# Flamingo block on one core: row maxima by transposes, a single bias product, and four steps at other slots

## The chip, the cores and the metric

The kernel runs on one core of a Trainium2 chip. The metric is the device time of one launch, in microseconds; lower is better. The core has five engines that run at the same time and meet at semaphores: TensorE (PE, with its weight loads listed apart as PEld), VectorE (DVE), ScalarE (ACT), GpSimd (POOL) and SyncE (SP), which here only issues transfers. Each engine works through its own instructions in the order in which the program has them.

## The reference

```python
x = x + tanh(g_xattn) * attention(layernorm(x), ctx)     # 32 batches of 256 rows of 256
x = x + tanh(g_ffn)   * moe(layernorm(x))                # 8 experts, top 2, limited capacity

# attention: 16 heads of width 16; keys and values: 77 of the context, then the 256 rows
q, k, v = layernorm(x) @ w_qkv.T
attn = softmax(q * scale @ concat(ctx_k, k).T)
out  = (attn @ concat(ctx_v, v)) @ w_proj.T + b_proj
# moe: softmax router, two experts a token, each expert keeps its `cap` largest gates
```

## The kernel before

The program has two stages. The attention stage does the first line of the reference for all 32 batches, and the second norm, the router and the scattering of rows to experts with it. The expert stage does the feed-forward layers, tile by tile. The change touches the attention stage and the constants made at the start.

**Slots.** The attention stage is one pipeline over slots, 16 to a batch, written out by hand: `due(b, h, slot)` says whether a step that belongs at `slot` of some batch falls into position `h` (0 to 15) of the batch now running. A slot below 0 belongs to a later batch, one above 15 to an earlier batch, so at every position h the engines work on several batches. "Slot 9" below means h = 9, whatever batch the step is for. Each engine has its own `body(b)` with a loop over h, and its order within that loop is its order on the chip. The middle batches run in a hardware loop of two batches a turn.

**What TensorE does in a slot** (`body`, line 1002). First `scores`: work that rides on the two score banks (transposing the attention's output back at slots 7, 11, 15 and 3, the router's product at 2, the count at 13), then the two products of a head with its queries in the rows (`pair`), 11 slots before that head is needed. VectorE takes the negative row maxima of each head from `pair` (`negall`, line 1172). Then `turned_scores`: the products of the next head with its keys in the rows, two for the head's own keys (`self_ps`) and one for the context's (`ctx_ps`); ScalarE takes their exponentials straight into `p` (lines 777 and 782). Then `values` at slots 4, 8, 12 and 0 (24 products into `o_ps`, four heads each), and one of the products or transposes that share the bank `misc`: q at 2 and 3, o at 5, k at 6 and 7, the projection at 9 and 10, v at 11 and 13, x at 14, the second norm's rows at 15. Each of these waits until `misc` was emptied by the step before it: by a copy on ScalarE (`take`, line 764), or, after the projection, by the residual on VectorE (line 1256).

**The way of the row maxima.** The maxima of four heads (a group j = 0 to 3) are turned on TensorE at slots 9, 13, 1 and 5 by a float32 product with the identity (line 934), which the chip runs as two products. It stands in `turned_scores` between the self products and the context's product, and one semaphore, `ctx_scored`, tells of both. ScalarE scales them to `negs` in the next slot (line 789). SP stores them to DRAM at slots 11, 15, 3 and 7 (`save_max`, line 512) and loads them back as one more row of the stacked queries at slots 13, 1, 5 and 9 (`max_rows`, line 516). TensorE waits for that row before the self products of heads 0, 4, 8 and 12, which stand at slots 15, 3, 7 and 11 (line 922).

**SP's queue.** All of SP's transfers are issued in the order of its `body` (line 537): in each slot first `max_rows` and `save_max`, then the others. By position h: 15 `save_max` 1 and the stacked q; 0 the stacked k and `store_weights` (768 KB of split expert weights); 1 `max_rows` 1; 2 the context's values; 3 `save_max` 2 and x; 5 `max_rows` 2, `save_q`, the residual's x; 7 `save_max` 3; 9 `max_rows` 3; 10 `save_k`, `load_weights`; 11 `save_max` 0; 12 `store_x1`; 13 `max_rows` 0. `save_q` and `save_k` wait for GpSimd to split q and k into high and low halves.

**VectorE's order.** In a slot `between` is called for four quarters; after quarter 0 comes the bank of the slot before (`scored_bank`, line 1150), with the maxima. The residual stands at slot 11, quarter 2; the second norm's statistics at slot 11, quarter 3, and slot 12, quarter 2.

**Bias.** The projection ends with two products of a one-row `ones16` with the high and the low part of the bias (lines 991 and 992), for each half of the rows.

Of the kernel before, what the change touches and what calls it, by code (L numbers as in the profile page):

```python
# [5 lines left out]
ALU = mybir.AluOpType  # L6
# [3 lines left out]
B, N, C, NC = 32, 256, 256, 77  # L10
H, D = 16, 16
# [36 lines left out]
RESIDUAL, STATS2, NORM2 = (27, 2), ((27, 3), (28, 2)), ((30, 0), (30, 2))  # L48
# [109 lines left out]
def flamingo_block(nc, x, ctx_kT, ctx, g_xattn, g_ffn, wqkvT, wprojT, b_proj, router_w, gate_w, up_w, down_w, out):  # L158
# [7 lines left out]
    with ctx_stack:  # L166
# [29 lines left out]
        braw = sb("braw", [1, 256])  # L196
# [5 lines left out]
        bp = sb("bp", [1, 2, 256], F16)  # L202
# [251 lines left out]
        def _(sp):  # L454
# [77 lines left out]
            sp.dma_start(braw[:], b_proj.rearrange("(a n) -> a n", a=1)).then_inc(s_const, 16)  # L532
# [4 lines left out]
            def body(b):  # L537
                for h in range(H):
                    for j in range(4):
                        if n := due(b, h, 4 * j - 3):  # L540
                            max_rows(n, j)
                        if n := due(b, h, 4 * j - 5):
                            save_max(n, j)
                    if n := due(b, h, -45):
                        load_x(n)
                    if n := due(b, h, -27):
                        save_q(n)
                    if n := due(b, h, -22):
                        save_k(n)
                    if n := due(b, h, -17):  # L550
                        stack(n, qst, q_turn, q_saved, q_stacked)
                    if n := due(b, h, -16):
                        stack(n, kst, k_turn, k_saved, k_stacked)
                    if n := due(b, h, -14):
                        load_ctx_values(n)
                    if n := due(b, h, -6):
                        load_weights(n)
                    if n := due(b, h, 5):
                        load_residual(n)
                    if n := due(b, h, 16):  # L560
                        store_weights(n)
                    if n := due(b, h, 28):
                        store_x1(n)
# [59 lines left out]
        def _(pool):  # L623
# [12 lines left out]
            chain(pool.memset(seen[:], 0.0))  # L636
            chain(pool.memset(va[:], 1.0))
# [122 lines left out]
        def _(act):  # L760
            act.wait_ge(s_const, 208)
# [8 lines left out]
            def body(b):  # L770
                for h in range(H):
# [28 lines left out]
                    if n := due(b, h, USES["v"] + 1):  # L800
                        act.wait_ge(filled, use(n, "v") + 1)
                        wait(act, pv_done, 4 * (n.n - 1))
                        act.copy(v_view(n.par, 0, 2)[:, :, :, 0:D], misc[:].rearrange("p (t h d) -> p t h d", t=2, h=H)).then_inc(emptied, 1)
                    for a, slot in enumerate(OT_SLOT):
                        if n := due(b, h, slot):
                            act.wait_ge(pv_done, 4 * n.n + a + 1)
                            older = (n, BACK_SLOT[a - 2]) if a > 1 else (n.prev(), BACK_SLOT[a + 2])
                            if not (isinstance(n.n, int) and older[0].n < 0):
                                act.wait_ge(scored, bank_use(*slot_of(*older))[0] + 1)
                            act.copy(oTs[:, a % 2 * N:a % 2 * N + N], o_ps[:, a % 2 * N:a % 2 * N + N]).then_inc(ot_out, 1)  # L810
                    if n := due(b, h, USES["o"] + 1):
                        wait(act, o_split, n.n)
                        take(n, "o", oT[:])
# [43 lines left out]
        def _(pe):  # L857
# [56 lines left out]

            def turned_scores(b, h):
# [11 lines left out]
                u = ctx_use(b, h)  # L927
                if u is None:
                    return
                wait(pe, ctx_exp, u)  # L930
                for j, slot in enumerate(NEG_SLOT):
                    if m := due(b, h, slot):
                        pe.wait_ge(maxed, m.n * H + 4 * j + 4)
                        last = mm(ctx_ps[0:8, NEG_AT:NEG_AT + 128], negall[:, 8 * j:8 * j + 8], ident[:], True, True)
                if bs:
                    last = mm(ctx_ps[0:NC, 0:N], kst[rows, n.par, a, c, N:NK], qst[rows, n.par, a, c], True, True)
                last.then_inc(ctx_scored, 1)
# [20 lines left out]
            def step(b, name, halves=(0, 1)):  # L958
# [24 lines left out]
                elif name == "proj":  # L983
                    if halves[0] == 0:
                        pe.wait_ge(o_split, b.n + 1)
                    for t in halves:
                        dst = misc[:, t * 256:t * 256 + 256]
                        for n, (l, s) in enumerate(((oTh, 0), (oTl, 0), (oTh, 1))):
                            for c in (0, 1):
                                mm(dst, l[:, c, t * 128:t * 128 + 128], wp[:, s, c, :], n == 0 and c == 0, False)  # L990
                        mm(dst, ones16[0:1, :], bp[:, 0, :], False, False)
                        last = mm(dst, ones16[0:1, :], bp[:, 1, :], False, True)
# [9 lines left out]
            def body(b):  # L1002
                for h in range(H):
                    scores(b, h)
# [101 lines left out]
        def _(dve):  # L1106
# [19 lines left out]
            dve.wait_ge(s_const, 208)  # L1126
# [4 lines left out]
            link(dve.tensor_copy(bp[:, 0], braw[:]))  # L1131
            dve.tensor_tensor(bp[:, 1], braw[:], bp[:, 0], ALU.subtract).then_inc(s_made, 1)
# [399 lines left out]
```

## Time and profile before

| | us |
|---|---|
| median of 3 runs | 2280.79 |
| lowest and highest | 2276.05, 2286.11 |
| the profiled execution | 2290.55 |
| its span, first to last instruction | 2288.5 |
| attention stage in it, from the first self product of batch 0 | 66.6 to about 1010 |
| expert stage in it, after a stretch of searches and loads | 1085 to 2288.5 |

The page has a line of busy time for each engine, a strip of 40 slices, the chain of work that ended last, and the costliest groups of instructions. A busy PE is one that has a product under way; products overlap, and a product at the lower clock is as busy as one at the full clock. In the timeline a row gives its start, its length, the engine and line, what is written from what, how often in a row, and in brackets how long the engine had been idle and what ended that.

### The profile page before, as it was taken

To read this page: it belongs to the slowest core of one execution; us is meant where nothing else is said; L and a number is where in the kernel's file an instruction comes from. 1 tells how busy PE (TensorE), PEld (TensorE's weight loads), DVE (VectorE), ACT (ScalarE), POOL (GpSimd) and SP (SyncE) were. 2 spreads that over 40 slices of the span, in tenths; PEclk is the share of its full clock that TensorE was granted. 3 is DMA by queue.
4 is the path that set the end of the run, shared out by engine and by line. 5 is a ranking of instruction groups with operands and counts; after the bars stand their busy time and mean duration, and the time that the engine had idled before them with its cause. 6 is when DMAs were issued, how large, how long until landed. Compare 5 with 4: busy or idle time off the path is not lost. (4 is left out here: it accounts for less than half of the span.)

```text
span 2288.5 us, 59957 instructions
## 1 busy us (share of the span) xinstructions
PE 2098.0 (92%) x19217; PEld 1526.6 (67%) x19217; DVE 1447.1 (63%) x4596; ACT 1067.7 (47%) x2812; POOL 842.6 (37%) x933
## 2 busy tenths in 40 slices
PE   2999899899999999994995999999999999999998
PEld 1454445444454545442875888888888888888887
DVE  2577787777777777743884555555555555555554
ACT  0576666666666666641332333333333333333333
POOL 4455566666665666532003121121212121212112
PEclk9899999999999999955998999999999999999999
DMA  3566555555555655515003424242232331415122
GB/s 76 131 163 169 160 162 163 162 158 167 159 165 159 171 169 160 161 56 208 23 15 41 139 37 138 37 139 36 74 101 32 89 85 32 142 32 147 28 37 28
DMA packets 215648, 248.98 MB, mean 109 GB/s; under 512 B 56865, under 2 KB 198946, under 8 KB 215586
## 3 DMA queue, kind: packets, MB, share of 16 engines
q1 hardware_dynamic: 188994, 212.53, 32.1%
q0 software_dynamic: 26592, 35.67, 9.0%
q8 instruction: 34, 0.56, 0.1%
q14 instruction: 28, 0.23, 0.0%
HBM read 326.22 MB, written 101.22 MB: 187 GB/s over the span
## 5 line engine op out<-in xcount | busy, mean ns | idle before, releaser
L859 PE MATMUL pair<-eTh,wb 128*128 128x256 f16 x4544 | 683.6, 273 | 2.5 <-DVE eTl L1383 1.5
L846 ACT ACTIVATE sg<-pair 128x256 f32<-128x256 f32 x568 | 218.2, 384 | 713.4 <-PE pair L859 713.4
L1470 DVE TENSOR_TENSOR h<-sg,pair 128x256 f32<-128x256 f32 x568 | 239.3, 421 | 463.3 <-ACT sg L846 462.4
L1172 DVE TENSOR_REDUCE negall<-pair 128x2 f32<-128x666 f32 x512 | 426.5, 834 | 166.7 <-PE pair L859 165.5
L745 POOL DMA_INDIRECT out<-y,toki x130 | 202.1, 1554 | 837.4 <-DVE y L1393 785.5
L859 PEld LDWEIGHTS pair<-eTh,wb 128*128 128x128 f16 x4544 | 445.6, 99 | 53.8 <-DVE eTl L1383 1.9
L777 ACT ACTIVATE p<-self_ps 128x512 f32<-128x512 f32 x512 | 306.4, 598 | 322.3 <-PE self_ps L859 319.1
L859 PE MATMUL pair<-eTl,wb 128*128 128x256 f16 x2272 | 434.4, 273 | 0.0
L859 PE MATMUL o_ps<-wb,hh 128*128 128x256 f16 x1120 | 229.6, 273 | 22.5 <-DVE hl L1388 22.5
L859 PE MATMUL self_ps<-qst,kst 49*128 49x256 f16 x1024 | 211.8, 289 | 39.4 <-DMA qst<-max_turn 37.1
L859 PE MATMUL pair<-kst,qst 48*128 48x333 f16 x1024 | 243.8, 322 | 2.3 <-DVE negall L1172 2.0
L859 PEld LDWEIGHTS pair<-eTl,wb 128*128 128x128 f16 x2272 | 222.7, 98 | 26.2
L1388 DVE TENSOR_TENSOR hl<-h,hh 128x256 f16<-128x256 f32 x568 | 237.2, 418 | 0.2
L859 PE MATMUL ctx_ps<-wb,hh 128*128 128x256 f16 x1152 | 235.4, 272 | 1.3 <-ACT hh L834 0.7
L834 ACT CAST hh<-h 128x256 f16<-128x256 f32 x568 | 225.5, 397 | 0.2 <-DVE h L1470 0.2
L859 PE MATMUL o_ps<-p,va 128*32 128x256 f32 (+1 forms) x3072 | 220.0, 425 | 0.0
L782 ACT ACTIVATE p<-ctx_ps 77x256 f32<-77x256 f32 x512 | 191.7, 374 | 1.7 <-PE ctx_ps L859 1.3
L859 PE MATMUL ctx_ps<-wb,hl 128*128 128x256 f16 x576 | 156.9, 272 | 0.0
L654 POOL DMA_INDIRECT slots<-row,idx x128 | 131.0, 1023 | 68.9 <-DVE idx L1233 30.8
L859 PE MATMUL o_ps<-wb,hl 128*128 128x256 f16 x560 | 152.8, 273 | 0.0
L859 PE MATMUL ctx_ps<-qst,kst 49*77 49x256 f16 x512 | 151.1, 295 | 0.2
L859 PEld LDWEIGHTS o_ps<-p,va 128*32 128x32 f32 (+1 forms) x3072 | 93.8, 119 | 79.9 <-issue 32.7
(248 smaller groups left out, 3063.2 us busy)
## 6 DMA issues: line engine op xcount, KB each, us to landing
wb<-wsplit SPq DMA_DIRECT2D x73, 3072.0 KB, 11.8
wsplit<-wout SPq DMA_DIRECT2D x32, 768.0 KB, 6.6
xe<-slots SPq DMA_DIRECT2D x72, 260.0 KB, 2.7
kst<-k_turn SPq DMA_DIRECT2D x64, 252.0 KB, 5.2
qst<-q_turn SPq DMA_DIRECT2D x64, 192.0 KB
k_turn<-ks SPq DMA_DIRECT2D x32, 336.0 KB, 2.3
xb<-x SPq DMA_DIRECT2D x32, 256.0 KB, 3.6
q_turn<-qs SPq DMA_DIRECT2D x32, 256.0 KB, 2.2
```

Of the source, the lines that this page charges most:

```text
L654: pool.indirect_dma_start(out=slots[:], out_offset=bass.IndirectOffsetOnAxis(ap=idx[:, b.par, c, t:t + 1], axis=0), in_=row[:, b.par, t], ...
L745: pool.indirect_dma_start(out=out[:], out_offset=bass.IndirectOffsetOnAxis(ap=toki[:, t.par, s:s + 1], axis=0), in_=y[:, t.par, s], in_off ...
L777: act.activation(p[:, s % 8, 0:2].rearrange("p k q -> p (k q)"), self_ps[:], ACT.Exp).then_inc(self_exp, 1)
L782: last = act.activation(p[0:NC, bh[1] % 8, 2], ctx_ps[0:NC, 0:N], ACT.Exp)
L834: act.copy(hh[:, c % 4], h32[:, c % 2]).then_inc(hhi_done, 1)
L846: act.activation(sg[:, c % 2], bank[c % 4 // 2][:, c % 2, 0:TS], ACT.Silu, scale=1.0 / WS).then_inc(silu_done, 1)
L859: return pe.matmul(out_, l, r, start=start, stop=stop, **kw)
L1172: last = dve.tensor_reduce(negall[:, at_:at_ + 2], bank[half][:, :, 0:NK], AX, ALU.max, negate=True)
L1388: dve.tensor_tensor(hl[:, c % 4], h32[:, c % 2], hh[:, c % 4], ALU.subtract).then_inc(hlo_done, 1)
L1470: dve.tensor_tensor(h32[:, c % 2], sg[:, c % 2], bank[c % 4 // 2][:, c % 2, TS:2 * TS], ALU.mult).then_inc(mult_done, 1)
```

## The change

Row maxima: a new function `turn_maxima` runs at the head of slots 9, 13, 1 and 5, before `scores`. It waits for the exponential of the context scores (`ctx_exp`) and for the maxima, and turns `negall` by one transpose into the place that the product had. In `turned_scores` only the self and context products are left.

Bias: `bp` becomes a tile of 128 rows, zero but for row 0 (high part) and row 32 (low part); one product with the full `ones16` replaces two. The bias is loaded twice, `bp` is cleared on GpSimd at the start, and VectorE makes one more copy; the counts of loaded constants become 224.

ScalarE: at slot 6 the copy of o's transpose (`take` of "o") comes ahead of the copy of the attention's output (`oTs`).

VectorE: the residual is asked for at slot 11, quarter 1, and the second norm's statistics at slot 11, quarter 2, and slot 12, quarter 0, which is ahead of `scored_bank`.

SP: `save_q` moves from slot 5 to 8, `save_k` from 10 to 12, `store_weights` from 0 to 4.

```diff
-RESIDUAL, STATS2, NORM2 = (27, 2), ((27, 3), (28, 2)), ((30, 0), (30, 2))
+RESIDUAL, STATS2, NORM2 = (27, 1), ((27, 2), (28, 0)), ((30, 0), (30, 2))
...
-        bp = sb("bp", [1, 2, 256], F16)
+        bp = sb("bp", [128, 256], F16)
...
-                    if n := due(b, h, -27):
+                    if n := due(b, h, -24):
                         save_q(n)
-                    if n := due(b, h, -22):
+                    if n := due(b, h, -20):
                         save_k(n)
...
-                    if n := due(b, h, 16):
+                    if n := due(b, h, 20):
                         store_weights(n)
...
+                    if n := due(b, h, USES["o"] + 1):
+                        wait(act, o_split, n.n)
+                        take(n, "o", oT[:])
                     for a, slot in enumerate(OT_SLOT):
...
-                    if n := due(b, h, USES["o"] + 1):
-                        wait(act, o_split, n.n)
-                        take(n, "o", oT[:])
...
+            def turn_maxima(b, h):
+
+                for j, slot in enumerate(NEG_SLOT):
+                    if n := due(b, h, slot):
+                        u = ctx_use(b, h)
+                        wait(pe, ctx_exp, u)
+                        pe.wait_ge(maxed, n.n * H + 4 * j + 4)
+                        last = pe.transpose(ctx_ps[0:8, NEG_AT:NEG_AT + 128], negall[:, 8 * j:8 * j + 8], ident[:])
+                        if not head_due(b, h, T_LAG):
+                            last.then_inc(ctx_scored, 1)
...
-                u = ctx_use(b, h)
-                if u is None:
-                    return
-                wait(pe, ctx_exp, u)
-                for j, slot in enumerate(NEG_SLOT):
-                    if m := due(b, h, slot):
-                        pe.wait_ge(maxed, m.n * H + 4 * j + 4)
-                        last = mm(ctx_ps[0:8, NEG_AT:NEG_AT + 128], negall[:, 8 * j:8 * j + 8], ident[:], True, True)
-                if bs:
-                    last = mm(ctx_ps[0:NC, 0:N], kst[rows, n.par, a, c, N:NK], qst[rows, n.par, a, c], True, True)
-                last.then_inc(ctx_scored, 1)
+                    u = ctx_use(b, h)
+                    wait(pe, ctx_exp, u)
+                    mm(ctx_ps[0:NC, 0:N], kst[rows, n.par, a, c, N:NK], qst[rows, n.par, a, c], True, True).then_inc(ctx_scored, 1)
...
-                        mm(dst, ones16[0:1, :], bp[:, 0, :], False, False)
-                        last = mm(dst, ones16[0:1, :], bp[:, 1, :], False, True)
+                        last = mm(dst, ones16[:], bp[:], False, True)
...
                 for h in range(H):
+                    turn_maxima(b, h)
                     scores(b, h)
```

## Rows read from the trace of the kernel before

**Rows 1.** Page, part 1: busy time, share of the span, instructions.
```profile
PE 2098.0 (92%) x19217; PEld 1526.6 (67%) x19217; DVE 1447.1 (63%) x4596; ACT 1067.7 (47%) x2812; POOL 842.6 (37%) x933
```
**Rows 2.** By stretch: length, busy PE, PEld, DVE, ACT, POOL, PEclk, DMA share, GB/s.
```profile
66.62:931.21 864.59, 792.06 (x7721) 425.34 (x7721) 650.41 (x1760) 572.70 (x1444) 534.28 (x680) 0.96 0.58 161
784.66:813.41 28.75, 26.30 (x271) 14.50 (x270) 23.18 (x64) 19.76 (x52) 18.95 (x24) 1.00 0.63 170
842.15:873.41 31.26, 29.23 (x271) 15.22 (x270) 22.70 (x64) 19.97 (x52) 19.01 (x24) 0.89 0.54 156
842.15:849.68 7.53, 6.85 (x69) 3.96 (x68) 5.81 (x15) 5.34 (x14) 5.50 (x6) 1.00 0.94 244
849.68:856.51 6.83, 6.56 (x44) 2.58 (x44) 1.71 (x5) 3.08 (x8) 3.27 (x6) 0.50 0.37 116
```
**Rows 3.** Waits from 66.62 to 931.21: us in total, times, longest us.
```profile
PE self_ps L859 <- DMA qst<-max_turn: 35.3, 31, 2.9
...
PE misc L859 <- DVE xr L1256: 16.9, 27, 0.8
...
PE misc L859 <- ACT oT L767: 9.2, 28, 0.3
```
**Rows 4.** Timeline of SP: some issues in slots 10 to 1 of one batch.
```profile
805.28 0.37 SPq L495 DMA_DIRECT2D k_turn<-ks  x1
...
811.29 0.51 SPq L516 DMA_DIRECT2D qst<-max_turn  x1
...
815.29 0.39 SPq L480 DMA_DIRECT2D wsplit<-wout  x1
815.82 0.51 SPq L516 DMA_DIRECT2D qst<-max_turn  x1
```
**Rows 5.** Timeline of PE: slots 1 and 2; the self products of slot 3, twice.
```profile
816.61 0.31 PE L859 MATMUL pair<-kst,qst 48*128 48x333 f16 x1
...
816.99 0.39 PE L859 MATMUL ctx_ps<-ident,negall 128*8 128x128 f32 x2
...
817.54 1.06 PE L859 MATMUL pair<-rout,xn2T 128*128 128x8 f32 x8
818.53 0.31 PE L859 MATMUL pair<-kst,qst 48*128 48x333 f16 x1
...
818.96 0.61 PE L859 MATMUL misc<-xTh,wq 128*128 128x256 f16 x4
...
821.29 0.39 PE L859 MATMUL self_ps<-qst,kst 49*128 49x256 f16 x2 [0.89 <-DMA qst<-max_turn]
...
849.95 0.60 PE L859 MATMUL self_ps<-qst,kst 49*128 49x256 f16 x2 [0.82 <-DMA qst<-max_turn]
```
**Rows 6.** Timeline of PE: the end of slot 10 and slot 11.
```profile
804.93 0.38 PE L859 MATMUL misc<-wp,oTh 128*128 128x256 f16 x2
805.25 0.39 PE L859 MATMUL misc<-bp,ones 1*128 1x256 f16 x2
805.56 0.44 PE L887 MATMUL pair<-ident,oTs 128*128 128x128 f32 x2
805.94 0.31 PE L859 MATMUL pair<-kst,qst 48*128 48x333 f16 x1
...
807.25 0.39 PE L859 MATMUL misc<-wv,xTh 128*128 128x256 f16 x2 [0.81 <-DVE xr L1256]
```
**Rows 7.** Timeline of DVE: its last idle time before the residual, and the residual.
```profile
799.41 0.21 DVE L1164 RECIPROCAL rden<-pair 128x8 f32<-128x8 f32 x1 [0.29 <-PE pair L859]
...
806.46 0.73 DVE L1256 SCALAR_TENSOR_TENSOR xr<-misc,tgx,xr 128x512 f32<-128x512 f32 x1
```
**Rows 8.** Timeline of ACT: two copies of slot 6, one of slot 14.
```profile
797.06 0.34 ACT L810 COPY oTs<-o_ps 128x256 f32<-128x256 f32 x1
797.31 0.57 ACT L767 COPY oT<-misc 128x512 f32<-128x512 f32 x1
...
811.89 0.59 ACT L803 COPY va<-misc 128x512 f32<-128x512 f32 x1 [0.23 <-PE misc L859]
```
**Rows 9.** Timeline of DVE at the start: a copy of the bias.
```profile
26.08 0.28 DVE L1131 CAST bp<-braw 1x256 f16<-1x256 f32 x1
```

More of the change, by code:

```diff
@@ L195, in flamingo_block @@
         praw = sb("praw", [128, 2, 256])
-        braw = sb("braw", [1, 256])
+        braw = sb("braw", [33, 256])
         rout = sb("rout", [128, 2, 8])
@@ L531, in _ @@
                     sp.dma_start(praw[r:r + 32, a // 2], wprojT[c * 128 + a * 32:c * 128 + a * 32 + 32]).then_inc(s_const, 16)
-            sp.dma_start(braw[:], b_proj.rearrange("(a n) -> a n", a=1)).then_inc(s_const, 16)
+            for r in (0, 32):
+                sp.dma_start(braw[r:r + 1], b_proj.rearrange("(a n) -> a n", a=1)).then_inc(s_const, 16)
             sp.dma_start(rout[:], router_w.rearrange("(k p) n -> p k n", p=128)).then_inc(s_const, 16)
@@ L636, in _ @@
             chain(pool.memset(seen[:], 0.0))
+            chain(pool.memset(bp[:], 0.0))
             chain(pool.memset(va[:], 1.0))
@@ L760, in _ @@
         def _(act):
-            act.wait_ge(s_const, 208)
+            act.wait_ge(s_const, 224)
             act.activation(tgx[:], tgx[:], ACT.Tanh).then_inc(s_tanh, 1)
@@ L1125, in _ @@
             dve.tensor_scalar(padrow[:, :, C], slot_num[:], float(T), None, ALU.add).then_inc(s_padrow, 1)
-            dve.wait_ge(s_const, 208)
+            dve.wait_ge(s_const, 224)
             link(dve.tensor_scalar(wraw[:, :, 0:256], wraw[:, :, 0:256], D ** -0.5, None, ALU.mult))
@@ L1130, in _ @@
                 link(dve.tensor_tensor(w[:, 1], src, w[:, 0], ALU.subtract))
-            link(dve.tensor_copy(bp[:, 0], braw[:]))
-            dve.tensor_tensor(bp[:, 1], braw[:], bp[:, 0], ALU.subtract).then_inc(s_made, 1)
+            for r in (0, 32):
+                link(dve.tensor_copy(bp[r:r + 1], braw[r:r + 1]))
+            dve.tensor_tensor(bp[32:33], braw[32:33], bp[32:33], ALU.subtract).then_inc(s_made, 1)
             dve.wait_ge(s_tanh, 2)
```

## Prediction

> **What bounds the kernel now.** The busy line of the page comes first: PE is busy for 92% of the span, DVE for 63% [rows 1]. That hides two things, the clock and the waits inside a batch, so the attention stage has to be read batch by batch. The windows [rows 2] run from the first self product of one batch to that of the next. Two batches take 28.75 and 31.26 us with the same work; the shorter ran at a granted clock of 1.00, the longer at 0.89, since 6.83 us of it, from 849.68 on, ran at 0.50 [rows 2]; PE then stood idle for 0.82 us until 849.95 [rows 5]. Read next, the waits of PE in that stage [rows 3]: 35.3 us for rows of maxima that SP loads back, then 16.9 for the residual and 9.2 for the copy of o. The rest of a batch is products one behind the other, so PE sets the pace, except where one of these holds it.
>
> The largest wait has a visible cause in SP's queue [rows 4]. `max_rows` 1 is issued at 815.82, right behind the 768 KB of `store_weights` at 815.29; its row is in at 821.29, when PE's self products start after 0.89 us of idling [rows 5]. That is 5.5 us for 2 KB.
>
> The residual's wait is of another kind. From 799.41, when DVE last idled, to the residual's end at 807.19 (806.46 + 0.73) it has no gap [rows 7], and PE takes up v at 807.25 after 0.81 us [rows 6]. So from slot 7, where that chain starts, to slot 11 the batch is paced by DVE, and time that PE saves in slots 8 to 10 only makes this wait longer.
>
> **Stores at other slots.** `store_weights` leaves the place in front of `max_rows` 1. What is still ahead of that row are the stacked q and k, 2 x 192 and 2 x 252 KB; at the 244 GB/s of the stretch ahead of slot 3 [rows 2] these 888 KB take 3.6 us, at a batch's mean of 170 5.2, and they are issued between 811.8 and 815.3 [rows 4], so they end at 817 to 819. PE would want the row at about 819.9: idle since 820.40 (821.29 - 0.89), with the two pair products under way before. With the savings below it comes 0.4 us sooner. The slack is half a microsecond to two and a half, so I take 33 of the 35.3 us as gone; the bounds are 0 and 35.3.
>
> The store now stands in slot 4 between `save_max` 2 and `max_rows` 2, with x ahead of it. At 244 GB/s it is in the way for 3.1 us, and x, with 334 KB, for 1.4. The nearest row for a wait that the store makes is slot 3's, 35.3 / 31 = 1.1 us [rows 3]; as much at most I give to slot 7. But `scores` of slot 7 stands ahead of the self products, so DVE's chain starts on time; the wait is covered by the one for the residual, 0.81 us now and about 1.5 after the savings. Without that cover it costs up to 1.1 us a batch.
>
> `save_q`, 384 KB or 2.3 us, now lies between `save_max` 3 and its row, which has until slot 11. `save_k`, 504 KB, joins `store_x1`, 256 KB, ahead of `max_rows` 0: 4.5 us at 170. On the other hand `save_max` 0 no longer stands behind `save_k`, which waits for GpSimd until 805.28, nor are its 2 KB stuck until 811.29 [rows 4]; it can go some 4 us earlier. Row 0 is wanted at 813.41 [rows 2]. No cost, but see the third rival. The waits of SP on GpSimd's splits get shorter, and what stood behind them on SP moves up.
>
> **The clock.** The low level begins beside the wait in slot 3 [rows 2, 5]; if the wait goes, I expect it to go too. The mean of 0.96 over 864.59 us [rows 2] is 2 x 0.04 x 864.59 = 69 us at the low level. Price: 31.26 - 28.75 = 2.51 us for 6.83 us at the low level, or 0.37 us for each, so 25 us in all (0 to 25).
>
> **Maxima.** Slot 1 takes 0.93 us from its first pair product to the next step (816.61 to 817.54), slot 2, without maxima, 0.43 (818.53 to 818.96) [rows 5]: the float32 product costs 0.50 us, since it also pulls the context's product out of its overlap with the others. Two transposes at the head of a slot, the change to the pair products included, take 0.38 (805.56 to 805.94) [rows 6]; one is between half of that and all. I take 0.21, near the half, as most of it goes with the number. So 0.29 us is saved, at four places:
> - slot 1: in full, 32 x 0.29 = 9 us; what follows there on PE waits for nothing near.
> - slot 5: ScalarE's exponential of the self scores starts 0.21 later, behind the transpose, and its copy of o, for which PE waits in slot 6, starts 0.25 earlier by the swap (797.31 - 797.06, [rows 8]). Net 0.04, 1 us. So maxima and swap don't add: they are in one loop. The copy `oTs` ends about 0.5 us later, and PE needs it in slot 7 about a microsecond after.
> - slot 9: 0, paced by DVE.
> - slot 13: PE waits in slot 14 for v's copy, which waits for PE's products for at most 0.23 us (811.89, [rows 8]); ScalarE's work before that copy starts later by the transpose. About half of 0.23 is left, 4 us.
> Together 14 us; bounds 0 and 37 (4 x 32 x 0.29).
>
> The turn now waits for `ctx_exp` ahead of `scores`; queued behind it are the pair products, and DVE for these. In the slot before stand 24 products of `values`, which is longer than ScalarE's two exponentials, so I count nothing. The wait for the maxima is the one that `scores` made anyway.
>
> **Bias.** Two one-row products take 0.31 us (805.25 to 805.56) and a change of rows before them [rows 6]; one full product saves about 0.2, twice a batch, 13 us in all. They lie in slots 9 and 10, ahead of the residual: 0, hidden by DVE's chain; 13 if that cover fails.
>
> **Statistics and start.** In DVE's queue nothing stands between the residual's old and new place, so it runs when it did. The statistics go ahead of one reduction, about 0.25 us later for a bank that PE wants more than a slot later: 0, 0.25 us a batch (8 us) either way at most. At the start DVE makes one more copy like that at 26.08, 0.28 us [rows 9], GpSimd clears a tile and SP loads a row, all before PE's first product: I add 0.6 us.
>
> **Sum.** -33 - 25 - 14 + 0.6 = -71.4 us against the profiled execution, 2290.55 (span 2288.5 and 2.05 around it), gives 2219. That execution is 9.8 us above the median of the runs; taken off the median, 2280.8 - 71.4 = **2209 us**.
>
> **Rivals.**
> 1. *The low clock stays.* PE's wait in slot 11 grows from 0.81 to about 1.5 us (0.29 + 0.2 + 0.2 more), longer than the 0.82 us in slot 3 beside which the clock fell [rows 5]. The 25 us are not won: 2234. For it: the idle time is of that size. Against it: in the batch at 1.00 PE waited 0.81 us in slot 11 without such an effect [rows 2, 6]. The Trainium skill, "TensorE: Matmul & The Clock Gate", Part 4, says that a transpose doesn't count as a busy PE for the full clock; four products become transposes here, so by that rule this rival gains. The trace has twenty transposes a batch already, and the batch at 1.00 holds all of them. Chance 0.18.
> 2. *The wait only moves.* The store in slot 4 holds row 2 beyond its cover. Then 33 and 25 stay lost and the maxima alone are won: 2267. For it: the 5.5 us that row 1 takes behind that store. Chance 0.09.
> 3. *Slower.* Row 0 now comes late in slot 15, where nothing covers it. If `save_max` 0 still landed at 811.29 and row 0 needed 5.5 us as row 1 does, it would come at 816.8, 3.4 us after 813.41: 31 x 3.4 = 105 us, less the 33 and 14 won, no clock won: 2281 + 58 = 2339. It decides from about 1.5 us of lateness. Against it: the earlier issue. Chance 0.05.
> 4. *Part of it fails to come*, as when the transposes cost what the product did or rows 1 are late by half: some 2245. Chance 0.08.
>
> **How the numbers follow.** My forecast has 0.60. Its own range is 2186 (25 more, as part of the 37 and 13 us comes through) to 2224. The range of 8 in 10 takes in the first rival and most of the fourth: 2186 to 2250. About 0.5%, or 11 us, is what a measurement of this kernel tells from no change; below 2269 lie the forecast, rivals 1 and 4 and over half of rival 2: faster 0.87; same 0.07; slower 0.06.
>
> **What would show it.** PE's wait for `max_turn` under 5 us; batches of some 27.3 us at a clock of 1.00; the wait for the residual up to about 1.5 us in slot 11; slot 1 shorter by 0.29. I am wrong if that wait turns up in slot 7 or 15, if the clock still falls beside slot 11, or if DVE's chain from slot 7 stretches, since it then sets the batch.

## The result and the profile after

The changed kernel took 2200.9 us (median of 4 runs, 2188.36 to 2206.5) against 2278.42 us (2273.24 to 2286.11) for the kernel before in the same runs: a ratio of 0.9649, 95% interval 0.9599 to 0.97. The prediction was 2209, with 2186 to 2250 as its range. The profiled execution after took 2188.36 us (span 2186.1), 12.5 us below its median; the one before lay about as far above its own. The comparisons below therefore go by batches and not by the two spans.

The first line of the page answers to [rows 1], the windows to [rows 2] (columns as there): the stretch of 864.59 us, one batch, and one short stretch behind slot 11.

```profile
PE 2010.1 (92%) x19025; PEld 1511.3 (69%) x19025; DVE 1446.5 (66%) x4597; ACT 1055.0 (48%) x2812; POOL 842.9 (39%) x934
```
```profile
66.62:931.21 864.59, 803.08 (x8186) 455.99 (x8187) 702.09 (x1908) 613.12 (x1574) 574.44 (x728) 0.98 0.64 172
748.12:775.54 27.42, 25.53 (x265) 14.61 (x265) 22.85 (x64) 19.51 (x51) 18.91 (x24) 1.00 0.66 178
577.93:581.34 3.41, 3.41 (x36) 1.39 (x34) 3.03 (x10) 0.86 (x2) 0.93 (x2) 0.50 0.22 76
```

PE's share is unchanged at 92%, but the same 864.59 us now hold 8186 products and not 7721. This batch takes 27.42 us; the mean of batches 4 to 28 is 27.40, against 30.06 before. Of those 25 batches 3.4 us ran at a granted clock of 0.50, the third window; before it was 64.8 us.

The waits of PE from 60 to 930 us answer to [rows 3] (us in total, times, longest):

```profile
PE misc L861 <- DVE xr L1262: 35.4, 30, 1.7
PE misc L874 <- ACT va L805: 6.6, 29, 0.2
PE pair L889 <- DVE negall L1178: 5.3, 24, 0.3
PE misc L861 <- ACT oT L769: 4.8, 29, 0.2
...
PE self_ps L861 <- DMA qst<-max_turn: 1.1, 5, 0.3
```

The wait for the rows of maxima fell from 35.3 to 1.1 us. The wait for the residual rose from 16.9 to 35.4, 1.2 a batch. With SP's moves alone, below, it is 21.6, so most of that rise is not what slot 3 gave back: it comes with the time that PE saves in slots 7 to 10.

PE's rows of one batch answer to [rows 5, 6]: slot 1, slot 3, the end of slot 9, and slot 11.

```profile
751.31 0.27 PE L924 MATMUL ctx_ps<-ident,negall 128*8 128x128 f32 x1
751.51 0.31 PE L861 MATMUL pair<-kst,qst 48*128 48x333 f16 x1
...
751.95 1.06 PE L861 MATMUL pair<-rout,xn2T 128*128 128x8 f32 x8
...
754.36 0.45 PE L861 MATMUL pair<-kst,qst 48*128 48x333 f16 x2
754.78 0.39 PE L861 MATMUL self_ps<-qst,kst 49*128 49x256 f16 x2
...
765.51 0.27 PE L861 MATMUL misc<-bp,ones 128*128 128x256 f16 x1
...
767.39 0.43 PE L889 MATMUL pair<-ident,oTs 128*128 128x128 f32 x2 [0.22 <-DVE negall L1178]
...
769.49 0.39 PE L861 MATMUL misc<-wv,xTh 128*128 128x256 f16 x2 [1.23 <-DVE xr L1262]
```

Slot 1 takes 0.20 us for the turn and 0.44 from its pair products to the router, 0.64 where it was 0.93. In slot 3 no wait is marked, but the self products start 0.42 us behind the first pair product, where in other slots they start within 0.2 us of it: row 1 comes just then. SP's rows of the same slots, which answer to [rows 4], show why:

```profile
747.43 0.83 SPq L507 DMA_DIRECT2D qst<-q_turn  x2
...
749.20 0.79 SPq L507 DMA_DIRECT2D kst<-k_turn  x2
750.12 0.50 SPq L516 DMA_DIRECT2D qst<-max_turn  x1
...
754.81 0.38 SPq L480 DMA_DIRECT2D wsplit<-wout  x1
755.81 0.49 SPq L516 DMA_DIRECT2D qst<-max_turn  x1
```

`store_weights` is gone from ahead of row 1 (749.20, 750.12), but the stacked k, 504 KB, is still there, and the row arrives 4.7 us after its issue. By the trace the second load of k landed at 754.66, 0.12 us before the self products started. From the first load of q to that landing the 888 KB of q and k took 7.23 us. In that stretch the DMA engines were busy for 0.92 of the time and moved 153 GB/s, all transfers together:

```profile
747.43:754.66 7.23, 7.21 (x73) 4.46 (x71) 5.97 (x16) 5.89 (x15) 4.50 (x5) 1.00 0.92 153
```

### The profile page after: what moved, and what is told of

Its sections match the earlier page's. It is cut to its first block and busy times, and to the rows that moved or that the text cites. A ratio compares the mean times of both kernels' runs of the same rounds, so it can differ in the third digit from the quotient of the medians.

```text
span 2186.1 us, 59504 instructions
## 1 busy us (share of the span) xinstructions
PE 2010.1 (92%) x19025; PEld 1511.3 (69%) x19025; DVE 1446.5 (66%) x4597; ACT 1055.0 (48%) x2812; POOL 842.9 (39%) x934
## 5 line engine op out<-in xcount | busy, mean ns | idle before, releaser
L861 PE MATMUL pair<-kst,qst 48*128 48x333 f16 x1024 | 235.8, 312 | 2.7 <-DVE negall L1178 2.2
L861 PE MATMUL self_ps<-qst,kst 49*128 49x256 f16 x1024 | 202.0, 278 | 6.2 <-ACT p L779 4.2
L861 PE MATMUL o_ps<-p,va 128*32 128x256 f32 (+1 forms) x3072 | 197.8, 391 | 0.0
L861 PE MATMUL ctx_ps<-qst,kst 49*77 49x256 f16 x512 | 144.8, 283 | 0.6
L861 PEld LDWEIGHTS o_ps<-wb,hh 128*128 128x128 f16 x1120 | 109.3, 98 | 39.6 <-issue 23.6
```

The lines of the kernel that those rows point to most:

```text
L861: return pe.matmul(out_, l, r, start=start, stop=stop, **kw)
```

## The experiments

The runs were made in groups, each with the kernel before beside it; that kernel's median was 2276, 2268, 2270 and 2268 us in the four groups below and 2278 beside the changed kernel. Runs of different groups are therefore compared by their ratios to it and not by their microseconds.

The table is worked out from PE's rows: the time from a slot's first pair product to that of the next slot, as the median over the batches of 5 to 27 without low clock, summed over groups of slots. A batch runs here from slot 11 to the next slot 10. A turn at the head of a slot counts to the slot before it.

| us, slots | before | SP's moves alone | product for the maxima | changed | k behind the row | routing late | split late |
|---|---|---|---|---|---|---|---|
| 11 | 1.70 or 2.07 | 2.02 | 2.49 | 2.49 | 2.49 | 1.87 | 2.17 |
| 12 to 15 | 6.62 | 6.62 | 6.68 | 6.38 | 6.38 | 6.77 | 7.45 |
| 0 and 1 | 3.90 | 3.90 | 3.90 | 3.73 | 3.74 | 3.73 | 3.80 |
| 2 and 3 | 4.06 | 2.62 | 2.61 | 3.03 | 2.62 | 3.05 | 2.61 |
| 4 to 6 | 5.20 | 5.25 | 5.16 | 5.12 | 5.16 | 5.12 | 5.17 |
| 7 to 10 | 7.02 | 7.02 | 6.65 | 6.67 | 6.63 | 6.67 | 6.63 |
| batch | 28.5 or 28.9 | 27.43 | 27.50 | 27.40 | 27.01 | 27.23 | 27.84 |

Slot 11 of the kernel before has two lengths: 1.67 to 1.71 us in the 12 of the batches 5 to 27 in whose slot 3 the clock had fallen, and 2.01 to 2.07 in the 11 others.

### Which of SP's moves

The kernel before with the store alone at its new slot:

```
-                    if n := due(b, h, 16):
+                    if n := due(b, h, 20):
                         store_weights(n)
```

> The kernel before with one edit: the weights' store at slot 4 instead of 0. Theory (the store ahead of row 1 makes the wait, and the wait makes the low clock): PE's wait for rows of maxima falls from 37 us to under 8, the low clock in the attention stage from about 70 us to under 15, time 2278 - 33 - 25 = 2220 (2210 to 2235). Rival A (the cheaper, earlier turning of the maxima is what brings the rows in time): the wait stays at 30 us or more, 2278 (2265 to 2285). Rival B (SP being held by GpSimd's splits of q and k is what makes the rows late): the wait stays as well, 2278.

Measured: 2214.67 us, ratio 0.9725 (0.9691 to 0.9759), about 63 us less than before by the ratio. The prediction's terms for the store, 33 and 25, are 58. PE's waits:

```profile
PE misc L859 <- DVE xr L1256: 21.7, 28, 0.8
...
PE self_ps L859 <- DMA qst<-max_turn: 6.1, 8, 1.7
```

Of the rows' wait 6.1 us is left in eight waits, most of it in the first batches; three of them, 3.6 us, are for row 0 in slot 15. The kernel before with `save_q` and `save_k` moved as well:

```
-                    if n := due(b, h, -27):
+                    if n := due(b, h, -24):
                         save_q(n)
-                    if n := due(b, h, -22):
+                    if n := due(b, h, -20):
                         save_k(n)
```

> The kernel before with SP's three moves and nothing else of the change. Theory (bias, order of copies, statistics and maxima bring next to nothing, the moves of q and k spare the waits of the first batches and of the entry to the hardware loop that the store's move alone left): 2200 (2195 to 2208), as the whole change. Rival (the moves of q and k are worth nothing, the last 14 us below the store's move alone come from bias and copies): 2215 (2209 to 2222).

Measured: 2198.64 us, ratio 0.9673 (0.9633 to 0.9714): the whole gain of the change, within the intervals. Of the wait for the rows 0.2 us is left, in slot 3, and 740 us in the middle ran at a full clock, second line, where the kernel before had 0.96, first line.

```profile
160.00:900.00 740.00, 677.44 (x6631) 364.50 (x6628) 564.21 (x1554) 487.36 (x1229) 468.41 (x594) 0.96 0.58 162
```
```profile
160.00:900.00 740.00, 698.35 (x7241) 387.42 (x7240) 621.16 (x1697) 531.35 (x1349) 506.15 (x642) 1.00 0.65 177
```

### The change without the store's move, and without any of SP's

The changed kernel with `store_weights` back at slot 0:

```
-                    if n := due(b, h, 20):
+                    if n := due(b, h, 16):
                         store_weights(n)
```

> The changed kernel with the weights' store alone back at slot 0; q and k are stored at their new slots. Theory: the wait for row 1 comes back, some 1.1 us a batch or more, 2255 to 2270. Rival B (the stores of q and k did it): 2201 (2190 to 2215), under 8 us of waits.

Measured: 2272.4 us, ratio 0.9978 (0.9954 to 1.0002), a little above the expected 2255 to 2270 and no faster than before; the wait for the rows is back with 32.0 us. The changed kernel with all three of SP's moves undone:

```
-                    if n := due(b, h, -24):
+                    if n := due(b, h, -27):
                         save_q(n)
-                    if n := due(b, h, -20):
+                    if n := due(b, h, -22):
                         save_k(n)
-                    if n := due(b, h, 20):
+                    if n := due(b, h, 16):
                         store_weights(n)
```

> The changed kernel with the three steps of SP back at their old slots; maxima, bias, copy order and statistics as changed. Theory: the wait in slot 3 and the low clock come back, 30 us or more of waits, and only the 14 us of the maxima are won: 2264 (2250 to 2275). Rival A: no wait to speak of, 2201 (2190 to 2215).

Measured: 2288.76 us, ratio 1.0043 (1.0012 to 1.0074), 0.4% slower than before. That missed the expectation of 2264.

```profile
PE self_ps L861 <- DMA qst<-max_turn: 40.3, 30, 2.1
PE misc L861 <- DVE xr L1262: 32.2, 27, 1.4
```
```profile
160.00:900.00 740.00, 661.96 (x6442) 369.73 (x6437) 553.76 (x1538) 478.97 (x1226) 466.77 (x590) 0.94 0.58 162
```

What PE saves by transposes and a shorter bias goes into the two waits: 40.3 us for the rows and 32.2 for the residual, where it was 35.3 and 16.9 [rows 3]. There was also more low clock, 88.7 us in batches 4 to 28 where it was 64.8. The run with the store alone put back has the same 88.7 with a wait for the rows of 32.0, shorter than before; so the length of that wait alone doesn't explain it, and what does stays open. The saving on PE ahead of a row that arrives at a fixed time was worth nothing here, and with the clock a little less than nothing.

### The maxima as a product, as before

The changed kernel with `turn_maxima` taken out and the product back in `turned_scores`, between the self products and the context's:

```
...
+                for j, slot in enumerate(NEG_SLOT):
+                    if m := due(b, h, slot):
+                        pe.wait_ge(maxed, m.n * H + 4 * j + 4)
+                        last = mm(ctx_ps[0:8, NEG_AT:NEG_AT + 128], negall[:, 8 * j:8 * j + 8], ident[:], True, True)
...
-                    turn_maxima(b, h)
```

> The changed kernel with the maxima turned as before, by a product between the self and the context products. Theory (0.29 us is saved at four places, but slot 9 is covered by VectorE's chain and slots 5 and 13 mostly by ScalarE's copies): 14 us are lost, 2215 (2208 to 2225); the wait in slot 11 shrinks by about 0.3 us, slot 1 is longer by 0.29. Rival C (all four places count): 37 us are lost, 2238. Rival A: the wait for the rows comes back as well, 2260.

Measured: 2198.78 us, ratio 0.9667 (0.9632 to 0.9702). That missed 2215: with a ratio of 0.9649 for the changed kernel, the transposes brought nothing that can be measured. The table shows where it went. Against the product, the transposes save 0.30 us in slots 12 to 15, 0.17 in 0 and 1 and 0.04 in 4 to 6. Slots 2 and 3 take 0.42 more. The row of slot 3 doesn't come earlier because PE does.

### Row 1 ahead of the stacked k

If row 1 waits behind the stacked k, the k can be loaded behind it:

```
-                    if n := due(b, h, -16):
+                    if n := due(b, h, -15):
                         stack(n, kst, k_turn, k_saved, k_stacked)
```

> The changed kernel with the stacked k loaded one slot later, behind row 1 of the maxima. Theory G (slot 3 takes 1.61 us where 1.20 would do, since row 1 still comes behind the stacked k, and that is where the time saved on the maxima went): slot 3 falls to about 1.2 us, time 2201 - 12 = 2189 (2182 to 2195). Rival (k then comes too late for the pair products of slot 4, or slot 3 is held by something else): 2201 or more, with a new wait in slot 4.

Measured: 2190.17 us, ratio 0.9638 (0.9599 to 0.9677). Against the changed kernel's 0.9649 that is 2.5 us, well inside the intervals, where 12 were expected; so the time doesn't show the gain, and only the rows do. SP's and PE's:

```profile
743.38 0.50 SPq L516 DMA_DIRECT2D qst<-max_turn  x1
744.31 0.80 SPq L507 DMA_DIRECT2D kst<-k_turn  x2
```
```profile
748.82 0.31 PE L861 MATMUL pair<-kst,qst 48*128 48x333 f16 x1
748.83 0.39 PE L861 MATMUL self_ps<-qst,kst 49*128 49x256 f16 x2
```

The self products of slot 3 start beside the first pair product again, and slots 2 and 3 are back at 2.62 us. The batch is 27.01 us at full clock, 0.39 less: what the transposes save comes through in the slots as soon as the row is there. In batches 4 to 28 the clock was low for 6.8 us instead of 3.4.

### What paces slot 11

The wait for the residual, 1.2 us a batch, is now the largest. VectorE's chain from slot 7 to the residual's end took 7.41 us before in the batches with low clock in slot 3 and about 7.78 in the others, 7.70 to 7.78 with SP's moves alone, and 7.84 in the changed kernel. First, work was taken out of it. The sum `sel` (1.12 us) was made a reduction over one input:

```
-                    dve.tensor_tensor(sel[:], oh[:, 0], oh[:, 1], ALU.add).then_inc(sel_ready, 1)
+                    with nc.allow_low_precision(reason='sums of ones are exact'):
+                        dve.tensor_reduce(sel[:], oh[:].rearrange("p c t e -> p t e c"), AX, ALU.add).then_inc(sel_ready, 1)
```

> The changed kernel with one operation of the router, the sum of two one-hot rows (sel), made by a reduction that reads one tile instead of an addition that reads two. Theory D (VectorE's chain from slot 7 to the residual sets the batch, and sel takes 1.1 us for 16 elements only since GpSimd's subtraction runs beside it): sel falls to about 0.2 us, the chain from 7.84 to 6.95 us, PE's wait in slot 11 from 1.23 to 0.35, the batch from 27.4 to 26.5, time 2201 - 28 = 2173 (2165 to 2182). Rival E (the row in slot 3 or ScalarE's copies set the batch; the wait for the residual would only move): the chain is shorter, the time 2201. Rival F (sel is long whatever it reads): sel stays at 1.1 us, 2201.

Measured: 2191.89 us, ratio 0.9627 (0.9582 to 0.9673), no more than the intervals allow against the changed kernel. `sel` itself fell to 0.19 us, and yet the chain stayed at 7.84: `den` grew from 0.33 to 0.56, the two weights in `row` from 0.13 to 0.80. Then the first norm's statistics (0.97 us in the chain) were put four slots earlier, with x loaded two slots earlier:

```
-STATS1, NORM1 = ((-39, 2), (-38, 2)), ((-36, 2), (-35, 2))
+STATS1, NORM1 = ((-43, 2), (-42, 2)), ((-36, 2), (-35, 2))
...
-                    if n := due(b, h, -45):
+                    if n := due(b, h, -47):
                         load_x(n)
```

> The changed kernel with the first norm's statistics of a coming batch taken at slots 5 and 6, where VectorE idles, instead of 9 and 10, and x loaded two slots sooner for it. Theory D: 0.97 us leave the chain before the residual, the wait in slot 11 falls from 1.23 to about 0.3, the batch from 27.4 to 26.4, time 2201 - 29 = 2172 (2164 to 2182). Rival E: 2201. A third way (x ahead of the second row of maxima makes a new wait in slot 7): the chain is shorter but the wait for max_turn rises by over 10 us.

Measured: 2196.08 us, ratio 0.9666 (0.9627 to 0.9705). The chain took 7.83 us though 0.97 us had left it; the weights in `row` now took 0.95. Neither of these two gave the 2173 and 2172 us that were expected: later small operations grew by about what was taken out. The rows of the changed kernel show with what it lines up, first VectorE's, then GpSimd's (start, duration):

```profile
762.62 0.55 DVE L1214 TENSOR_TENSOR oh<-best_at,iota 128x32 f32<-128x32 uint32 x1
...
763.28 1.12 DVE L1218 TENSOR_TENSOR sel<-oh 128x16 f16<-128x16 f32 x1
...
767.33 0.13 DVE L1225 TENSOR_TENSOR row<-best,den 128x4 f32<-128x4 f32 x1
767.50 0.51 DVE L1227 TENSOR_TENSOR ohp<-oh,row 128x32 f32<-128x32 f32 x1
767.93 0.84 DVE L1178 TENSOR_REDUCE negall<-pair 128x2 f32<-128x666 f32 x1
768.69 0.73 DVE L1262 SCALAR_TENSOR_TENSOR xr<-misc,tgx,xr 128x512 f32<-128x512 f32 x1
```
```profile
762.52 0.61 POOL L661 CAST wout<-wst 128x512 f16<-128x512 f32 x1
763.20 1.17 POOL L663 TENSOR_TENSOR wout<-wst,wout 128x512 f16<-128x512 f32 x1
...
767.36 0.60 POOL L661 CAST wout<-wst 128x512 f16<-128x512 f32 x1
```

`oh` ends at 763.17 and GpSimd's cast at 763.13; `sel` at 764.40 and the subtraction at 764.37; `ohp` at 768.01 and the second cast at 767.96. Each of these small operations of VectorE takes two inputs from the state buffer, and each ends when the GpSimd operation beside it ends, however little it has to do. That is so in all 27 batches from 150 to 900 us: `oh`, `sel` and `ohp` end 0.03 to 0.05 us behind GpSimd. GpSimd's casts of 512 columns take 0.60 to 0.64 us in that stretch and its subtractions 1.15 to 1.17, with and without such a neighbour, so it is VectorE that is held. The maxima, which read a score bank, run through beside GpSimd at their 0.84 us. The Trainium skill, "SBUF — State Buffer", section "SBUF: two separate sides", states such a rule: VectorE and GpSimd share one pair of ports, which an operation holds to its end, and a VectorE operation with two inputs in the state buffer needs that pair when the GpSimd operation reads the state buffer. The trace agrees: the three ends lie within 0.05 us of GpSimd's. The next four runs put it to the test: theory P in the expectations is that GpSimd holds VectorE, rival Q that VectorE's own work paces the chain.

Two of these runs take one side each. The last routing steps go behind the residual, with GpSimd left alone:

```
-... (42, 0), (42, 2), (43, 0), (43, 2),
+... (42, 0), (43, 1), (43, 2), (43, 3),
```

> The changed kernel with the last three steps of the routing in front of slot 12 (the weights' quotient written to row, ohp, gall) moved behind the residual; their readers come later still. Theory P: what holds VectorE's chain from slot 7 to the residual is GpSimd's queue. From slot 6 on GpSimd runs without a pause, and VectorE's small products that read two tiles end when the GpSimd operation beside them ends: ohp ended with GpSimd's last cast to wout at 768.01 against 767.96 in the changed kernel, and at 710.56 against 710.50 and 714.96 against 714.92 in two variants. By P, with row and ohp behind the residual, the last slot's maxima start behind the aggregate of the statistics, at about 767.4 in that batch and not at 767.93, and the residual ends 0.4 to 0.6 us earlier. A batch gets as much shorter at most: 31 x 0.5 = 15 us, some 2186; the wait for xr falls from 1.2 to about 0.7 us. Rival Q, the chain is paced by what VectorE itself has to do: the three steps take 0.13 + 0.51 us beside a wait of nothing, so the same 0.5 us would come; P and Q differ in where the 0.5 us goes: by P another small product with two inputs ahead of the residual (den or sel) gets longer if GpSimd is still busy. Rival R, the chain is held by something else (PE's scores, the arrival of a row): the chain stays at 7.8 us and the time at 2200.

Measured: 2181.53 us, ratio 0.9613 (0.956 to 0.9666), the lowest of this study, though its interval overlaps the changed kernel's. The chain fell to 7.22 us, the wait for the residual to 0.60 a batch; 0.38 came back as a new wait for `o` in slot 12. P and Q both allow this. The other run moves no step of VectorE, only a split of the weights on GpSimd:

```
-W_SCALE, W_SPLIT = (1, 5, 9), (2, 6, 10)
+W_SCALE, W_SPLIT = (1, 5, 9), (2, 6, 13)
```

> The changed kernel with the third third of GpSimd's split of the expert weights in slot 13 and not in slot 10; no step of VectorE is moved. Theory P (GpSimd's queue holds the small products of VectorE): GpSimd's cast to wout at 767.36 (0.60 us) and its subtraction at 768.04 (1.15) no longer stand beside ohp, which then ends with the subtraction of k's split, at about 767.4, or takes its bare time of about 0.2 us; the residual ends 0.3 to 0.5 us earlier, the time falls by 31 x 0.3 to 0.5, 9 to 15 us, to some 2188. The split beside slot 13 may in turn lengthen one of VectorE's products there, where PE waits for nothing, so it costs at most 0.1 us a batch. Rival Q (VectorE's own work paces the chain, GpSimd doesn't matter): the chain stays at 7.8 us and the time within 4 us of the changed kernel's 2200.

Measured: 2210.1 us, ratio 0.9724 (0.9678 to 0.9769). The mechanism came as P has it, the time did not. VectorE's and GpSimd's rows:

```profile
778.22 0.19 DVE L1227 TENSOR_TENSOR ohp<-oh,row 128x32 f32<-128x32 f32 x1
...
783.53 1.17 DVE L1254 TENSOR_SCALAR xn<-xb,mv,rs 128x256 f32<-128x256 f32 x1
```
```profile
776.98 1.15 POOL L663 TENSOR_TENSOR ks<-kf,ks 128x512 f16<-128x512 f32 x1
...
783.39 1.16 POOL L663 TENSOR_TENSOR wout<-wst,wout 128x512 f16<-128x512 f32 x1
```

`ohp`, which starts when the subtraction is over, takes 0.19 us and not 0.51, and the chain 7.48. But now the normalization of x, 0.41 us elsewhere, stands beside the moved subtraction and takes 1.17. PE waits for the maxima behind it in slots 14 to 1, up to 0.7 us at a time and 1.3 us a batch:

```profile
PE misc L861 <- DVE xr L1262: 26.1, 30, 1.2
PE pair L889 <- DVE negall L1178: 21.3, 52, 0.7
PE pair L861 <- DVE negall L1178: 12.0, 48, 0.3
```

Rival Q, by which GpSimd doesn't matter, falls with these rows, in both directions: `ohp` got shorter and the normalization longer though nothing of VectorE's was moved. In all 26 batches from 150 to 900 us one of the two normalizations takes 1.17 or 1.18 us here; in the changed kernel none takes more than 0.41.

Last, all moves together: the stacked k behind row 1, the statistics earlier, `sel` as a reduction, the late steps and the late split, each by its diff above:

> The changed kernel with all moves that shortened a batch or should by theory P: the stacked k loaded behind the row of maxima 1, the first statistics four slots earlier, the two-input sum sel as a reduction of one input, the last routing steps behind the residual, and the third split in slot 13. By P nothing of VectorE's chain from slot 7 to the residual stands beside a GpSimd operation on two tiles but oh; the chain falls from 7.8 to about 6.5 us, the wait for xr from 1.2 us to nearly nothing, and a batch to 26.2 us or so: 2200 - 31 x 1.2 = 2163, with 0.4 us a batch of that from the stacked k. If the low clock is drawn in beside some other wait, 10 us more. By Q the moved work alone counts (0.97 + 0.93 + 0.6 us of VectorE's time), which gives the same chain, unless what remains is blocked in turn: then 2185.

Measured: 2189.83 us, ratio 0.9638 (0.9595 to 0.9682), 27 us above the expectation. The chain is 6.38 to 6.49 us, as forecast, and the wait for the residual 0.2 to 0.3 us. The waits that the split causes in slots 14 to 1 take it back:

```profile
PE pair L889 <- DVE negall L1178: 17.9, 29, 0.7
PE pair L861 <- DVE negall L1178: 12.0, 49, 0.3
PE misc L861 <- DVE xr L1263: 7.1, 30, 0.3
```

And the same with the split back in slot 10 and the late steps in slots 15 and 0:

```
-... (42, 0), (43, 1), (43, 2), (43, 3),
+... (42, 0), (47, 1), (47, 3), (48, 1),
-W_SCALE, W_SPLIT = (1, 5, 9), (2, 6, 13)
+W_SCALE, W_SPLIT = (1, 5, 9), (2, 6, 10)
```

> The kernel called best with two things put otherwise: GpSimd's third split is back in slot 10, so that it no longer stands in slot 13 beside the normalization of x (0.41 us alone, 1.17 beside GpSimd's subtraction, in split_late), and the three late routing steps run in slots 15 and 0, where VectorE idles, and not in slots 11 and 12. Theory P: nothing of VectorE's chain from slot 7 to the residual but oh then stands beside a GpSimd operation that holds it, the chain stays at 6.4 to 6.5 us and the wait for xr at 0.2 to 0.3 us, as in best; slots 14 to 1 fall back to those of the changed kernel (1.84, 1.09, 2.31, 1.43 us, 1.12 less than in best), and slot 12 to 2.25. The batch is then 25.7 us by the sum of the slots, against 27.40 in the changed kernel: 2201 - 31 x 1.7 = 2148; with some of it taken back in slot 3, where row 1 comes at a fixed time, up to 2165. Rival Q (GpSimd doesn't matter, the gain of best came from the moved work alone): putting the split back changes nothing, slots 14 to 1 stay as in best, 2190. Rival R: with PE's waits gone the next bound is VectorE itself in slots 12 to 15 and the time stays above 2175.

Measured: 2219.81 us, ratio 0.9795 (0.9766 to 0.9825). This missed by far. The chain was clear, 6.39 us, and slots 12 to 15 took 6.31. But `ohp` had been put beside another GpSimd operation, the subtraction that splits x. VectorE, GpSimd and PE:

```profile
715.80 1.14 DVE L1228 TENSOR_TENSOR ohp<-oh,row 128x32 f32<-128x32 f32 x1
```
```profile
715.73 1.17 POOL L663 TENSOR_TENSOR xTl<-xT,xTh 128x512 f16<-128x512 f32 x1
```
```profile
718.38 0.27 PE L924 MATMUL ctx_ps<-ident,negall 128*8 128x128 f32 x1 [0.87 <-DVE o L1183]
...
719.53 1.49 PE L861 MATMUL pair<-rout,xn2T 128*128 128x8 f32 x8 [0.45 <-DVE negall L1178]
```

It starts 0.07 us behind the subtraction and ends with it, at 716.94 against 716.90. VectorE's `o` comes late by that much, PE idles for 0.87 and 0.45 us in slots 0 and 1, and the clock falls right behind, at 719.97 in this batch:

```profile
714.25:744.20 29.95, 27.80 (x265) 15.88 (x265) 22.36 (x64) 19.63 (x52) 19.02 (x24) 0.89 0.58 163
744.20:772.50 28.30, 26.31 (x266) 15.16 (x265) 22.82 (x64) 19.52 (x52) 18.97 (x24) 0.94 0.65 173
```

So the run is the clearest case of the mechanism and no test of the gain behind it. A version with those steps clear of every GpSimd split wasn't run, nor was the kernel with the late routing and the stacked k behind row 1. So no run here turns the mechanism of slot 11 into a gain in time that is clear of the noise.

## Why the prediction was right, and where it was not

- **The stores: right in mechanism, and nearly in size.** The forecast was 33 for the wait and 25 for the clock. The wait for the rows fell by 34.2 us. The low clock of batches 4 to 28 fell from 64.8 to 3.4 us, which at the 0.37 us of the prediction is 23. The store alone brought about 63 us, SP's three moves together 74 (3.27% of 2268.01).
- **`save_q` and `save_k`: "no cost" held, and a gain was perhaps missed.** By the ratios (0.9725 and 0.9673) they brought some 12 us more, but the two intervals overlap. With the store alone 6.1 us of the rows' wait were left; with all three moves 0.2.
- **The maxima: the term that failed, and the slack of row 1 that it rested on.** The prediction had 0.29 us for a turn, and slot 1 shows just that. It counted slot 1 in full, since "what follows there on PE waits for nothing near", with half a microsecond to two and a half of slack for row 1, the saving already taken off. That slack rests on 3.6 to 5.2 us for the 888 KB of stacked q and k ahead of the row, at 244 and 170 GB/s. From the issue of q to the landing of k they took 6.9 to 7.5 us in batches 5 to 27; in the batch above that is 123 GB/s out of the 153 that were moved. So there was no slack, and row 1 came 0.42 us late. By the table the change beyond SP's moves saves 0.24 us in slots 12 to 15, 0.17 in 0 and 1 and 0.13 in 4 to 6, together 0.54 or 17 us, against 14 forecast; 0.41 of it is waited for in slot 3, and slot 11 takes 0.47 for the 0.35 saved in slots 7 to 10. The batch gains 0.03 us. The term of 14 us measured 5 by the ratios (0.9649 against 0.9673), with zero well inside the intervals.
- **Slots 8 to 10 and the bias at nothing: right.** Slots 7 to 10 got 0.35 us shorter, and all of it went into slot 11. The wait for the residual was forecast at up to 1.5 us and is 1.2.
- **VectorE's chain: right in effect, wrong in its cause.** It was read as VectorE's own work without a gap. It had no gap because small operations were drawn out to the end of GpSimd's: `oh` takes 0.18 us before where the clock had fallen in slot 3 and 0.42 to 0.50 in the other batches, 0.53 to 0.58 in the changed kernel. That the chain stretches was named as a sign of being wrong. Against the batches at full clock before it grew by less than 0.1 us, 7.78 to 7.84, and with SP's moves alone not at all.
- **The first rival (the low clock moves to slot 11): once in 25 batches**, at 577.93 behind a wait of 1.22 us. Of the rule on transposes that was weighed with it (the Trainium skill, "TensorE: Matmul & The Clock Gate", Part 4) no cost shows where the waits are gone: in batches 4 to 28 the clock was low for 3.4 us with the four transposes and not at all with the products in their place. Where the wait in slot 3 stays, the two kernels with the transposes, the store put back and all of SP's moves undone, have 88.7 us against 64.8 before. Their waits in slot 11 are longer too, and no run here separates the two.
- **The second and third rival:** no wait for a row turned up in slots 7 or 15.
- **The sum** came within 8 us by luck in part, because two errors had opposite signs: most of the 14 us for the maxima didn't come, and SP's moves brought some 16 more than 58. Of the 0.6 us at the start no run shows whether it reaches the attention stage: PE's first product comes at 31.4 us in the kernels with the new bias and at 30.6 in those without, but the first self products lie between 65.2 and 70.0 us in all the kernels, in no such order.

## What to carry to other kernels

A step that makes an engine earlier is worth nothing up to the next thing that arrives at a fixed time; find that thing's slack first, by the time that the transfers ahead of it took in the trace, and move what is queued ahead of it before shortening the engine's own work. Where small operations of VectorE take several times their usual duration, compare their ends with GpSimd's ends; here taking work out of VectorE left the chain as long as it was, and moving one of the two shortened it. Look where the moved one lands: twice here it met the next GpSimd operation, and once the clock fell as well.

## What the runs showed of the hardware

A VectorE operation of 32 columns with two inputs in the state buffer took 0.19 us alone and 1.14 beside a GpSimd subtraction; a normalization of 256 columns with one tile as its input took 0.41 and 1.17 (whether by the same rule, no run here tells). The maxima out of the score banks weren't drawn out, nor was a reduction over one tile (0.19 us beside a subtraction of 1.15).

The 2 KB of row 1 came in beside the end of the large transfers issued ahead of them: before, 5.5 us after their issue, with the 768 KB store landed at 821.32 and PE going on at 821.29; after, 4.7 us, with the stacked k landed at 754.66 and PE going on at 754.78.

The low clock does not follow from the length of one wait. Before, waits of 0.8 to 2.9 us in slot 3 had it beside them in 14 batches, and waits of 0.3 to 1.4 there did not in 14 others. One of 1.22 in slot 11 brought it in one of 25 batches, one of 1.6 there (the early statistics) in four; 0.87 and 0.45 close together in slots 0 and 1 in most; 0.7 in slot 14 and some more up to slot 1 (split late) in none of 25. What decides was not settled. Its price is steadier: 0.37 us lost for each us at half clock in the two batches of the prediction, 0.39 to 0.44 in the last kernel.
